# A second static unit for the fullest expert, and one overflow loop behind the last unit

### Which function is being tuned?

```python
def _L0_ffn_ref(x, gw1, gb1, gw2, gb2, we1, be1, we2, be2):     # x: 256 x 512
    gate_logits = jax.nn.relu(xf @ gw1 + gb1) @ gw2 + gb2
    gate_weights = jax.nn.softmax(gate_logits, axis=-1)
    top_w, top_idx = jax.lax.top_k(gate_weights, TOP_K)         # TOP_K = 2
    top_w = jax.nn.softmax(top_w, axis=-1)
    combine = combine.at[jnp.arange(T)[:, None], top_idx].add(top_w)
    for e in range(E):                                          # E = 8
        h = jax.nn.gelu(xf @ we1[e] + be1[e], approximate=False)    # 512 -> 1024
        y = h @ we2[e] + be2[e]                                     # 1024 -> 512
        out = out + combine[:, e:e + 1] * y
    return out.reshape(b, s, d)
```

### Which lines change?

The expert of rank 1 gets 192 places in place of 128: unit 1 takes the first 128, and a new light unit 2 takes places 128 to 191, with the same weights in the same slot (`fresh` is empty). There are now eight units, and the last one is gathered alone, with 64 columns, as the first is. The branches behind the units are replaced by one branch behind the last unit: if any expert is over its places, a loop over nine passes (eight experts, and expert 0 a second time) loads each expert's weights again and runs an overflow pass for it. Weight loads are now released by a unit's second product (`F0_y`), no longer by its edge products. Beyond that: edge products are distributed anew over the units, the split of the edge weights and the picks of unit 1 are made earlier on VectorE, the bias product with `be2` moves from unit 0 to unit 1, the picks of unit 0 are turned before the first expert product, values of the plan are read by each engine once, and a one-element Gelu is put on ScalarE ahead of the expert layer.

```diff
+UNITS = [Unit(0, False, (0, 0), 0, (0, 0), (0,), (64,), 2, 1),
+         Unit(1, True, (1,), 0, (1,), (1,), (128,), 2, 1),
+         Unit(2, False, (1, 1), 128, (1, 1), (), (64,), 3, 1),
+         Unit(3, True, (2,), 0, (2,), (2,), (128,), 2, 1),
+         Unit(4, True, (3,), 0, (0,), (0,), (128,), 3, 1),
+         Unit(5, False, (4, 4), 0, (1, 1), (1,), (64,), 3, 1),
+         Unit(6, False, (5, 5), 0, (2, 2), (2,), (64,), 3, 1),
+         Unit(7, False, (6, 7), 0, (0, 1), (0, 1), (32, 32), 3, 4)]
+ALONE = (0, LAST)
-CAPS = (64, 128, 128, 128, 64, 64, 32, 32)
+CAPS = (64, 192, 128, 128, 64, 64, 32, 32)
+RESTS = EXPERTS + 1
...
@@ sync engine: weight loads
-            sp.wait_ge(sig("hotw_used"), EDGES_TO[1])
-            load_expert(third, 0)
+            sp.wait_ge(sig("F0_y"), 1)
+            load_expert(expert_at(3), 0)
+            sp.wait_ge(sig("F0_y"), 3)
+            load_be1(expert_at(4), range(4), 0)
+            load_expert(expert_at(4), 1)
...
+            sp.wait_ge(sig("F0_plan"), 1)
+            crowded = sp.value_load(plan[0:1, 1, 0:1], min_val=0, max_val=1)
+            with sp.If(crowded > 0):
+                for r in range(RESTS):
+                    if r:
+                        sp.wait_ge(sig("rest_pe"), (r - 1) * REST_PE + 4)
+                    load_expert(r % EXPERTS, 0)
...
@@ VectorE: unit
-                    pick_tokens(UNITS[i + 1:i + 3])
+                    pick_tokens(*UNITS[max(i + 1, 2):i + 3])
...
-                crowded = dve.value_load(plan[0:1, 1, n.where[0]:n.where[0] + 1], min_val=0, max_val=1)
-                with dve.If(crowded > 0):
...
+                if i == LAST:
+                    some = dve.value_load(plan[0:1, 1, 0:1], min_val=0, max_val=1)
+                    with dve.If(some > 0):
+                        rests()
                 weighted(ahead)
 
+            pick_tokens(UNITS[1])
             weighted(UNITS[0].front)
...
@@ ScalarE
+            a.activation(gelu_ready[:], neg_m[:, 0:1], ACT.Gelu)
...
@@ TensorE
+            def gather(i):
+
+                alone = i in ALONE
+                pe.wait_ge(sig("F0_pickT"), i + (1 if alone else 2))
                 for c in range(DC):
-                    if first:
+                    if alone:
                         for t in range(NT):
+                            once = pickT[:, t, (i + 1) % 2, :].bitcast(F32).rearrange("p (b h s) -> p b h s", b=2, h=2)[:, :, 0, :]
+                            ins = mm(PS[:, (GB, HID0)[c // 2], (c % 2) * 2 * B:(c % 2 + 1) * 2 * B],
+                                     xn[:, t, c * P:(c + 1) * P], once, start=t == 0, stop=t == NT - 1)
...
+            def rests():
+
+                held = sum(0 in n.fresh for n in UNITS) * 16
+                pe.wait_ge(sig("F0_y_hi"), LAST + 1)
+                pe.wait_ge(sig("F0_y_lo"), LAST + 1)
+                with pe.Fori(0, RESTS) as r:
+                    pe.wait_ge(sig("rest_pick"), r + 1)
...
-                crowded = pe.value_load(plan[0:1, 1, n.where[0]:n.where[0] + 1], min_val=0, max_val=1)
-                with pe.If(crowded > 0):
-                    s = pe.value_load(plan[0:1, 2, n.where[0]:n.where[0] + 1], min_val=0, max_val=EXPERTS)
-                    for b in range(len(RESTS[i])):
-                        rest_of_expert(s + b, n.slots[b], i)
                 edges(EDGES_TO[i] + n.front, EDGES_TO[i + 1])
+                if last:
+                    some = pe.value_load(plan[0:1, 1, 0:1], min_val=0, max_val=1)
+                    with pe.If(some > 0):
+                        rests()
```

More of the change, by code:

```diff
@@ L39, with __init__ @@
 class Unit:
[L41 to L52, removed]
+    def __init__(self, index, heavy, where, first, slots, fresh, caps, front, back):
+        self.index, self.heavy, self.where, self.first = index, heavy, where, first
+        self.slots, self.fresh, self.caps, self.front, self.back = slots, fresh, caps, front, back
+UNITS = [Unit(0, False, (0, 0), 0, (0, 0), (0,), (64,), 2, 1),
[6 more added lines that the diff above has]
+         Unit(7, False, (6, 7), 0, (0, 1), (0, 1), (32, 32), 3, 4)]
 LAST = UNITS[-1].index
@@ L146, in build @@
         sorting = sb("sorting", [P, D])
+        rest_slot = sb("rest_slot", [P, NT, RESTS])
+        rest_cw = sb("rest_cw", [P, NT, RESTS])
+        rest_be1 = sb("rest_be1", [P, RESTS, HC])
         hid = hid0[:, 0:DC, :].rearrange("p k n -> p (k n)")
@@ L246, in build @@
         ranked = sorting[:, 288:304].rearrange("p (r e) -> p r e", r=2)
-        crowd, ahead_of = sorting[:, 304:312], sorting[:, 312:320]
+        crowd, crowded = sorting[:, 304:312], sorting[:, 312:313]
+        cap_of = sorting[:, 320:328]
+        cap_at = sorting[:, 384:448].rearrange("p (a b) -> p a b", a=EXPERTS)
         cross = supT[:, 0:2, :]
@@ L285, in build, with expert_order, at_place @@
         YB, GB = 6, 7
-        RESTS = [((0, 64), (0, 192)), ((1, 128),), ((2, 128),), ((3, 128),), ((4, 64),), ((5, 64),), ((6, 32), (7, 32))]
-        REST_PE, REST_DVE, REST_ACT = 5, 1, HC + 4
+        REST_PE, REST_ACT = 5, HC + 4
+        def expert_order(engine):
+            known = {0: 0}
+            def at_place(i):
+                if i not in known:
+                    known[i] = engine.value_load(plan[0:1, 0, i:i + 1], min_val=0, max_val=EXPERTS - 1)
+                return known[i]
+            return at_place
         block = ctx.enter_context(nc.Block())
@@ L343, in _ @@
             sp.wait_ge(sig("F0_order"), 1)
[L344 to L347, removed]
-            sp.wait_ge(sig("hotw_used"), EDGES_TO[1])
-            load_expert(third, 0)
-            sp.wait_ge(sig("hotw_used"), EDGES_TO[2])
-            load_be1(fourth, range(4), 1)
-            load_expert(fourth, 1)
@@ L364, in _ @@
-            sp.wait_ge(sig("hotw_used"), EDGES_TO[7])
+            expert_at = expert_order(sp)
+            load_expert(expert_at(1), 1)
+            load_expert(expert_at(2), 2)
+            load_be1(expert_at(1), range(4), 1)
+            sp.wait_ge(sig("F0_y"), 1)
[3 more added lines that the diff above has]
+            load_expert(expert_at(4), 1)
+            sp.wait_ge(sig("F0_y"), 4)
+            load_be1(expert_at(5), range(4), 1)
@@ new lines, in _ @@
+            load_expert(expert_at(5), 2)
+            sp.wait_ge(sig("F0_y"), 5)
+            load_expert(expert_at(6), 0)
+            sp.wait_ge(sig("F0_y"), 6)
+            load_be1(expert_at(6), (0, 1), 0)
+            load_be1(expert_at(7), (2, 3), 0)
+            load_expert(expert_at(7), 1)
+            sp.wait_ge(sig("F0_y"), 7)
+            load(w3_raw, L3_gnn_W.rearrange("(c p) n -> p c n", p=P), "ld_w3_raw")
+            sp.wait_ge(sig("F0_y"), 8)
+            sp.wait_ge(sig("F0_plan"), 1)
@@ L623, in _ @@
             dve.wait_ge(sig("const_iota"), 2)
+            dve.wait_ge(sig("ld_ew"), 16)
+            done(v.tensor_copy(ew_hi[:], ew[:]))
+            done(v.tensor_tensor(ew_lo[:], ew[:], ew_hi[:].bitcast(F32), ALU.subtract))
             for t in range(NT):
@@ L636, in over, with pick_tokens @@
                 return tile.unsqueeze(axis).broadcast_to(shape)
-            def pick_tokens(units):
+            expert_at = expert_order(dve)
+            def pick_tokens(*units):
                 for n in units:
@@ L642, in pick_tokens @@
                     if n.heavy:
-                        e = dve.value_load(plan[0:1, 0, n.where[0]:n.where[0] + 1], min_val=0, max_val=EXPERTS - 1)
+                        e = expert_at(n.where[0])
                         for t in range(NT):
@@ L646, in pick_tokens @@
                     elif len(n.caps) == 1:
-                        e = 0 if n.index == 0 else dve.value_load(plan[0:1, 0, n.where[0]:n.where[0] + 1], min_val=0,
-                                                                  max_val=EXPERTS - 1)
-                        first = iota[:, 0:2 * B].rearrange("p (b s) -> p b s", b=2)
+                        e = expert_at(n.where[0])
+                        first = iota[:, n.first:n.first + 2 * B].rearrange("p (b s) -> p b s", b=2)
                         for t in range(NT):
@@ L654, in pick_tokens @@
                         for b in range(2):
-                            e = dve.value_load(plan[0:1, 0, n.where[b]:n.where[b] + 1], min_val=0, max_val=EXPERTS - 1)
+                            e = expert_at(n.where[b])
                             for t in range(NT):
@@ L660, in pick_tokens @@
                                                       ALU.is_equal)
-                ins.then_inc(sig("F0_pickT"), 1)
-            pick_tokens(UNITS[0:1])
+                    ins.then_inc(sig("F0_pickT"), 1)
+            pick_tokens(UNITS[0])
             square = [P, EXPERTS, EXPERTS]
@@ L674, in _ @@
             done(v.tensor_reduce(ranked, of_rank, AX_X, ALU.add))
[L675 to L676 removed]
+            v.tensor_copy(plan[:, 0, :], ranked[:, 0, :]).then_inc(sig("F0_order"), 1)
             done(v.tensor_tensor(crowd, ranked[:, 1, :], caps[:], ALU.is_gt))
[L678 to L680 removed]
```

(164 more changed lines are left out.)

61 lines of the change are left out of this document (8 added, 53 removed).

### What did one profiled run look like?

How to read it: one execution, slowest core, us unless ns; L and a number is a source line. 1 busy time by engine, 2 the same in 40 slices (tenths; PEclk the granted TensorE clock), 3 DMA queues, 4 the chain that set the end, 5 groups by cost and what they waited for, 6 DMA issues and landing times. The chain is left out here.

```text
span 342.1 us, 4717 instructions
## 1 busy us (share of the span) xinstructions
PE 301.6 (88%) x1702; PEld 207.1 (61%) x1702; DVE 148.9 (44%) x472; ACT 65.2 (19%) x151; POOL 22.7 (7%) x64
## 2 busy tenths in 40 slices
PE   6887769794985989998989997999998989899996
PEld 6544666454835849685454346669587678464962
DVE  5985669513101003232454417663559341623521
ACT  1100451320311202221131110033034013010310
POOL 2500120000000000000000003010020010100000
PEclk9999998789898999999999999999999998999999
DMA  6899301999700006849493977200000004000001
GB/s 211 314 388 261 81 2 19 374 406 386 293 0 0 2 0 217 310 131 388 135 363 104 392 279 148 103 1 2 0 2 0 1 2 153 0 0 2 0 2 61
DMA packets 29452, 47.31 MB, mean 138 GB/s; under 512 B 11918, under 2 KB 12500, under 8 KB 29420
## 3 DMA queue, kind: packets, MB, share of 16 engines
q1 hardware_dynamic: 29420, 46.88, 39.5%
HBM read 46.35 MB, written 0.52 MB: 137 GB/s over the span
## 5 line engine op out<-in xcount | busy, mean ns | idle before, releaser
L1339 PE MATMUL PS<-gathT,ring 128*128 128x128 f32 x256 | 31.1, 284 | 4.2 <-issue 3.1
L1339 PEld LDWEIGHTS PS<-gathT,ring 128*128 128x128 f32 x256 | 30.8, 201 | 4.7 <-issue 3.1
L734 DVE SCALAR_TENSOR_TENSOR y_lo<-PS,w_slot,y_hi 128x512 fp32r<-128x512 f32 x7 | 5.3, 751 | 47.0 <-ACT y_hi L1076 47.0
L1204 PE MATMUL PS<-ones 128*128 128x128 f32 x166 | 23.8, 303 | 2.1 <-POOL ident L392 2.1
L1204 PEld LDWEIGHTS PS<-ones 128*128 128x128 f32 x166 | 22.8, 217 | 3.1 <-POOL ident L392 2.1
L699 DVE TENSOR_SCALAR hot_sr<-iota,edge_f 128x256 fp32r<-128x256 bf16 x32 | 11.2, 349 | 28.8 <-PE PS L1359 27.8
L1359 PE MATMUL PS<-hot_dw,hot_sr 128*128 128x512 f32 x64 | 20.8, 443 | 3.3 <-issue 3.3
L1462 PE MATMUL PS<-ring,hid 128*128 128x512 f32 x48 | 21.2, 595 | 1.9 <-ACT put L1018 1.9
L399 POOL TENSOR_SCALAR rstd<-mv 128x1 f32<-128x1 f32 x16 | 3.6, 222 | 284.8 <-DVE mv L471 284.8
L943 ACT ACTIVATE xnT<-PS 128x512 f32<-128x512 f32 x14 | 8.4, 597 | 69.5 <-PE PS L1149 69.5
L1359 PEld LDWEIGHTS PS<-hot_dw,hot_sr 128*128 128x128 f32 x64 | 11.6, 197 | 13.9 <-issue 11.4
(11 more groups left out here) (304 smaller groups left out, 487.6 us busy)
## 6 DMA issues: line engine op xcount, KB each, us to landing
ring<-in_L_ffn_we_dram SPq DMA_DIRECT2D x16, 2048.0 KB, 13.0
ring<-in_L_ffn_W_dram SPq DMA_DIRECT2D x2, 1024.0 KB, 12.7
ring<-in_L_ffn_W_dram SPq DMA_DIRECT2D x8, 256.0 KB, 4.5
ring<-in_L_gnn_W_dram SPq DMA_DIRECT2D x1, 2048.0 KB, 10.3
ring<-in_L_gnn_W_dram SPq DMA_DIRECT2D x1, 1024.0 KB, 6.8
w1g<-in_L_gnn_weight_dram SPq DMA_DIRECT2D x1, 1024.0 KB, 13.8
be_now<-in_L_ffn_be_dram SPq DMA_DIRECT2D x16, 64.0 KB, 2.0
ring<-in_L_ffn_We_dram SPq DMA_DIRECT2D x4, 256.0 KB, 3.5
```

What stands on the lines that cost most here:

```text
L1204: mm(PS[:, bank, 0:P], ones[:], ones[:], start=True, stop=True)
L1339: ins = mm(PS[:, HID0 + k // 4, (k % 4) * P:(k % 4 + 1) * P], we1_ring[u][:, c, k * P:(k + 1) * P], tokens[:, c, :], start=c == 0, stop=c ...
```

### How long did it take before?

| | |
|---|---|
| time, median of 3 runs | 343.73 us (342.92 to 344.42) |
| the profiled execution's own time / its span | 343.85 us / 342.1 us |
| TensorE busy | 301.6 us, 88% of the span |
| VectorE / ScalarE busy | 148.9 us / 65.2 us |
| granted TensorE clock, mean of the span | 0.969 of full speed |
| edge products (L1359) | 64 matmuls (two for each product), 20.8 us busy |
| expert weight loads into the ring | 16 of 2048 KB each, 13.0 us median from issue to landing |
| granted clock at 62.0 to 84.8 / 84.8 to 101.6 / 101.6 to 126.95 / 126.95 to 205.0 us | 0.85 / 0.90 / 0.93 / 1.00 |
| memory traffic in the same four stretches | 388 / 167 / 1 / 254 GB/s |

### What was predicted before the run?

TensorE was taken to bound the kernel in the expert layer. Terms: -25.3 + 9.5 + 2.5 + 1.2 - 1.3 = -13.4 us, with 0.7 us given back: 331.0 us predicted, range 327.0 to 336.0.

### Faster or slower?

The kernel now needs 8.7% less time.

The changed kernel takes 312.93 us (median of 4 runs, 312.61 to 313.33) against 344.08 us (4 runs). The quotient of these medians is 0.909; the ratio estimated from all runs is 0.9129, with a 95% interval of 0.9092 to 0.9166. The forecast was 331.0 us. The profiled execution took 313.01 us, its span is 311.3 us.

What follows compares the result with a forecast made beforehand.

Steps and rivals of the forecast that it cites:

- The block: Overflow block behind unit 1, run in series on TensorE for the fullest expert's remaining tokens: its removal saves 25.3 us.
- The unit that replaces it: New 64-place unit for those tokens, pipelined with its neighbours, weights already on chip: costs 9.5 us without its moved edge products.
- one more gather: Eight units need one more gather, at 64 columns: perhaps 3 us, less half a microsecond from the narrower first gather.
- one more wait: One more TensorE wait for picks, like that in unit 4, called likely: costs 1.2 us.
- The table load: ScalarE table load of 1.28 us ahead of the first Gelu moves to idle time: saves 1.3 us.
- The give-back: 0.7 us returned in the expert layer: weight loads lose the block's pause, and the last unit's weights are released late.
- The other side: Fullest expert holds over 192: nine overflow passes of some 22 us behind the last unit, near 530 us; slower: 0.05.

### Why the time fell by 31 us and not by 13

The main cause of the measured outcome is the overflow block behind unit 1, run in series for the fullest expert, together with the code for such blocks that TensorE had to jump over behind the other units. Without either, and with nothing put in their place (the tokens beyond 128 left out), the kernel before took 311.84 us against 343.09. That is 31.25 us, as much as the change gained in all (31.15 us): the block 25.4 us, the skipped branches 5.8 us. The unit that took the block's place cost 14.7 us in the trace, with the work that moved to it, and 12.3 us came back in unit 0 and in the later units.

- **The block: right.** The prediction read 25.3 us for it from the trace. Deleting it, with the skipped branches already gone, took the kernel from 337.28 to 311.84 us, 25.4 us.
- **The unit that replaces it: right in kind, too dear.** It was put at 9.5 us, with 2.5 us for one more gather and 1.2 us for one more wait: 13.2 us. In the traces, unit 1 and the unit after it take 14.7 us more than unit 1 without any overflow tokens, of which about 3.9 us is work that only moved there (the bias product, 1.98 us, and three edge products of 0.65 us each). That leaves 10.8 us. The lone 64-column gather took 1.89 us, not 3.
- **The failed step: the sum took the block's neighbours as fixed.** It had no term for the skipped branches, although the trace showed idle stretches of 2.03 and 3.06 us with no releaser just behind unit 0's branch. Deleting the branches whose block never ran in the kernel before, and nothing else, gave 5.8 us (337.28 against 343.09). Putting one back into the changed kernel behind unit 0, on TensorE alone, cost 7.8 us over two copies of the overflow loop (320.75 against 312.93) and 2.1 us over one (315.07). About half of what two copies cost was the idle stretch (4.19 us); behind it the clock was at 0.53 of full speed. The branches are the largest single part of the 18 us by which the forecast missed.
- **Also missed: unit 0 itself.** From the warm-up products (products of constants, ahead of unit 0) to unit 1 the changed kernel takes 17.5 us; the old one without any branch took 26.3 us. Of these 8.8 us about 3.3 us is work that moved later (the bias product and two edge products). Of the remaining 5.5 us the traces put 1.8 us ahead of unit 0's first product (5.63 against 3.84 us), 0.9 us from there to the transposes of its hidden features (7.24 against 6.36 us), and 2.9 us behind them. The last part goes with a fall of TensorE's clock to 1.2 GHz from about 64 to 72 us: in the old order the bias product, whose operands have 8 rows, stood right behind an idle stretch. Moving it back there, with the Gelu table load back on the path, brought the fall back (317.49 against 315.16 us with the table load alone). That the few rows are the reason is not shown. Of the 1.8 us part may not be owed to the change: the clock had fallen there too (warm-up products of 2.03 against 1.58 us), and the same instructions ran with that fall in the run with two skipped copies and without it in the trace of the changed kernel. The table load, forecast at 1.3 us, lengthened TensorE's wait by 0.85 us when it was put back, and the stretch that holds it by 0.36 us.
- **Later units: also missed.** They take 3.5 us less. Waits that stood at 4.2 us in sum (0.95, 1.16, 0.84, 1.28) are now 1.3 us (0.58, 0.76), and one edge product of 0.65 us went to an earlier unit. Which of the reorderings shortened each wait was not tried.
- **The give-back never came.** 0.7 us was kept for late weights, since the block's pause had hidden their loads. No wait of TensorE in the expert layer of the new trace is put down to a weight load.
- **The other side did not happen.** The loop behind the last unit does not run (no overflow pass is in the trace): no expert holds more than its places, the fullest not more than 192.

The parts add up in the traces: -25.7 (block) - 7.2 (jumps) - 8.8 (unit 0) + 14.7 (unit 2 and work moved to it) - 3.5 (later units) = -30.5 us, and the spans differ by 30.8.

### What carries over to other kernels?

Code that is jumped over need not be free on an engine that is the bottleneck: look behind each branch, and over the next matmuls (here the idle stretches stood at the jump and 9 to 23 matmuls behind it), for idle time without a releaser. They were longest here over much code and under heavy DMA traffic, and gone where the rare code was gathered in one place behind the last unit. Before pricing a change by the block that it removes, list every idle stretch and every fall of the clock in the stage that it rebuilds, and ask of each whether it survives. In these runs the bias product with its 8 rows went with a fall of the clock when it stood right behind a wait, and with none in the middle of dense work; it is worth trying such a move.

### What did the runs show of the hardware?

A branch that skips code cost TensorE microseconds. Behind unit 0 the weight loads fill the DMA engines (409 GB/s in the idle stretch with two skipped copies), and the traces count one instruction packet of 16 KB more with one skipped copy (15 against 14) and two more with two; the idle stretches were 2.76 us with one copy, 4.19 and 0.39 us with two. In time they lie together: with one copy a packet moves between 68.5 and 69.0 us, where the idle stretch of 68.68 to 71.44 us begins, and with two copies one moves between 69.5 and 70.0 us, in the stretch of 67.87 to 72.06 us. The old kernel fetched eight packets more on this queue with its skipped branches than without (21 against 13). The Trainium skill, on the page "Runtime: NRT & Kernel Launch", section "Instruction fetch mechanics", states that a taken branch whose target lies outside the pages already fetched forces a DMA fetch before execution goes on. The packet counts agree with it, and so does the idle stretch at the jump over two copies; with one copy TensorE first ran nine more matmuls. That weight loads lengthen the fetch fits the longer idle stretches behind unit 0 (2.03 and 3.06 us, against 1.28 us behind unit 6, where the queues moved 0 GB/s), but no run here changed the loads alone.

The clock's fall at 50 to 56 us was unlike that at 64 us: the traces of the changed kernel and of the one with the shorter jump lack it (warm-up products 1.58 us), and all others have it (1.91 to 2.51 us). The run with two skipped copies has the same instructions up to there as the changed kernel, and has the fall. It delayed unit 0's first product by 1.6 us (5.47 against 3.84 us after the start of the warm-up products); at unit 0's second product 0.6 us of that was left, so that much of the 7.8 us is not the branch's. Nothing in the programs here explains it.
